# Keys' rotation terms read by ScalarE and multiplied on GpSimd, with a new order of work

## The edit

The two terms of the keys (`read_qk` with `k` = 1) are read from `dve_bank` by ScalarE with the bias added, and GpSimd multiplies both by the table `rope_a` in one product before it adds them; a semaphore `term_ok` orders product and sum. The queries' terms stay on VectorE. `ORDER_A` is replaced: among other moves, `qk` of batch `s + 1` is issued at the end of step `s`, and `cut`, `load`, `rows` and `keep` have other lags and places.

```diff
@@ -229,16 +229,16 @@
 
 
 ORDER_A = [
-    ("qk", 0, 0), ("mT", 2, 0), ("sm", 1, 0), ("rows", 3, 0), ("read_ctxT", 4, 0), ("sm", 1, 1), ("ctxT", 4, 0),
-    ("read_qk", 0, 1), ("cut", 1, 0), ("scale", -1, 0), ("cut", 1, 1), ("qk", 0, 1), ("sm", 1, 2), ("sm", 1, 3),
-    ("pv", 3, 0), ("mT", 2, 1), ("sm", 1, 4), ("proj", 4, 0), ("read_mT", 2, 1), ("rstd2", 5, 0), ("read_proj", 4, 0),
-    ("load", 1, 0), ("sm", 1, 5), ("sm", 1, 6), ("stats2", 4, 0), ("pv", 3, 1), ("aggr2", 4, 0), ("sm", 1, 7),
-    ("ln", -2, 0), ("read_v", 0, 0), ("aggr", -2, 0), ("v", 0, 0), ("sm", 1, 8), ("scale2", 4, 0), ("pv", 3, 2),
-    ("load", 1, 1), ("read_pv", 3, 0), ("sm", 1, 9), ("read_xnT2", 4, 0), ("pv", 3, 3), ("bn", 5, 0), ("xb", 4, 0),
-    ("sm", 1, 10), ("sm", 1, 11), ("read_conv", 4, 0), ("xnT2", 4, 0), ("ctx", 3, 0), ("sm", 1, 12),
-    ("read_xnT", -1, 0), ("rows", 3, 1), ("keep", 5, 0), ("rstd", -1, 0), ("read_ctx", 3, 0), ("conv", 4, 0),
-    ("sm", 1, 13), ("ctx_scale", 3, 0), ("sm", 1, 14), ("read_mT", 1, 0), ("xnT", -1, 0), ("sm", 1, 15),
-    ("cut_max", 2, 0), ("read_qk", -1, 0), ("cut_max", 2, 1),
+    ("sm", 1, 0), ("read_mT", 2, 0), ("read_qk", 0, 1), ("sm", 1, 1), ("mT", 2, 0), ("read_ctxT", 4, 0), ("pv", 3, 0),
+    ("sm", 1, 2), ("ctxT", 4, 0), ("sm", 1, 3), ("read_mT", 2, 1), ("sm", 1, 4), ("read_proj", 4, 0), ("proj", 4, 0),
+    ("mT", 2, 1), ("sm", 1, 5), ("sm", 1, 6), ("pv", 3, 1), ("sm", 1, 7), ("ln", -2, 0), ("stats2", 4, 0),
+    ("aggr2", 4, 0), ("read_v", 0, 0), ("v", 0, 0), ("cut", 0, 0), ("aggr", -2, 0), ("sm", 1, 8), ("sm", 1, 9),
+    ("pv", 3, 2), ("cut_max", 2, 1), ("read_pv", 3, 0), ("pv", 3, 3), ("sm", 1, 10), ("cut", 0, 1), ("scale2", 4, 0),
+    ("read_xnT", -1, 0), ("sm", 1, 11), ("rstd2", 4, 0), ("ctx", 3, 0), ("xnT", -1, 0), ("read_ctx", 3, 0),
+    ("ctx_scale", 3, 0), ("sm", 1, 12), ("read_xnT2", 4, 0), ("sm", 1, 13), ("read_qk", -1, 0), ("xnT2", 4, 0),
+    ("rstd", -2, 0), ("cut_max", 1, 0), ("load", 0, 0), ("qk", -1, 0), ("sm", 1, 14), ("load", 0, 1), ("sm", 1, 15),
+    ("rows", 1, 0), ("xb", 3, 0), ("keep", 4, 0), ("bn", 5, 0), ("read_conv", 4, 0), ("rows", 1, 1), ("conv", 4, 0),
+    ("qk", -1, 1), ("scale", -2, 0),
 ]
 
 DVE_BANK = [("proj", 0), ("qk", 0), ("qk", 1), ("ctx", 0)]
@@ -287,6 +287,7 @@
         norm, norm2 = Norm(ctx, nc, "a_ln"), Norm(ctx, nc, "a_ln2")
         qk_ok = sem("qk_ok")
         cut = sem("cut")
+        term_ok = sem("term_ok")
         parts_ok = sem("parts_ok")
         q_out = sem("q_out")
         k_out = sem("k_out")
@@ -456,6 +457,13 @@
                             nc.scalar.copy(max_rows[:, k, :], act_bank_bf[0:2 * TOP * 4, 0:SEQ]).then_inc(act_read, 1)
                         elif what == "read_xnT":
                             nc.scalar.copy(m.xnT[:], act_bank[:, 0:SEQ]).then_inc(act_read, 1)
+                        elif what == "read_qk" and k == 1:
+                            act.wait_ge(dve_ps, dve_turn(s, lag, source, k) + 1)
+                            need(act, qk_ok, 2 * b)
+                            for i in range(2):
+                                e = nc.scalar.activation(m.rope_terms[:, i, SEQ:2 * SEQ], dve_bank[:, i * SEQ:(i + 1) * SEQ],
+                                                         ACT.Identity, bias=b_qk[:, 2 * i + 1:2 * i + 2])
+                            e.then_inc(dve_read, 1)
                         elif what == "read_ctxT":
                             nc.scalar.copy(ctxT[:], act_bank[:, 0:SEQ]).then_inc(act_read, 1)
                         elif what == "read_xnT2":
@@ -494,8 +502,8 @@
                                 need(dve, nmax_ok, 2 * b + k // 8 - 1)
                             nc.vector.tensor_reduce(nmax[:, k // 8, :, 1 - k % 2, k // 2 % 4], s_bank[:, k % 2], AX.X,
                                                     ALU.max, negate=True).then_inc(max_ok, 1)
-                        elif what == "read_qk":
-                            if k == 0 and b == 0:
+                        elif what == "read_qk" and k == 0:
+                            if b == 0:
                                 dve.wait_ge(m.consts_first, m.n_first)
                                 nc.vector.tensor_copy(m.b_v_wide[:], m.b_v_a[:].broadcast_to([P, P])).then_inc(wide_ok, 1)
                                 dve.wait_ge(dve_ps, 1)
@@ -585,6 +593,10 @@
                             cols = slice(k * SEQ, (k + 1) * SEQ)
                             links = 3 * (2 * b + k)
                             pool.wait_ge(dve_read, dve_turn(s, lag, "qk", k) + 1)
+                            if k == 1:
+                                nc.gpsimd.tensor_tensor(m.rope_terms[:, :, cols], m.rope_terms[:, :, cols], m.rope_a[:],
+                                                        ALU.mult).then_inc(term_ok, 1)
+                                pool.wait_ge(term_ok, b + 1)
                             nc.gpsimd.tensor_tensor(m.qkT[:, cols], m.rope_terms[:, 0, cols], m.rope_terms[:, 1, cols],
                                                     ALU.add).then_inc(qk_ok, 1)
                             need(pool, k_out if k else q_out, 16 * 3 * b)
```

## What the kernel has to compute

```python
# x: [32, 256, 128]; 16 heads of 8
h = layernorm(x)
q, k, v = h @ Wq + bq, h @ Wk + bk, h @ Wv + bv
q, k = rope(q), rope(k)              # x * cos + rot(x) * sin, positions of a 16 x 16 grid
p = softmax(q @ k.T * 8 ** -0.5)     # per head, in float32
x = x + (p @ v) @ Wo + bo
# then: x = x + ffn(layernorm(x)); x = x + attention_b(layernorm(x)); x = x + ffn(layernorm(x))
```

## Where the time went without the edit

| | |
|---|---|
| time, median of 3 runs | 1248.87 us (1246.86 to 1253.2) |
| the profiled execution's own time | 1247.15 us |
| its span | 1245.4 us |
| mean granted TensorE clock | 0.897 |
| TensorE busy in the span | 1016.2 us (82%) |
| VectorE busy | 1046.6 us (84%) |
| ScalarE busy | 910.6 us (73%) |
| GpSimd busy | 757.4 us (61%) |

### One profiled run, no edit

One profiled execution on the slowest core, in us unless ns is written; L12 is line 12 of the kernel. 1 busy time (PEld: TensorE's weight loads), 2 busy tenths in 40 slices (PEclk: granted clock), 3 DMA queues, 4 the chain that ended last, 5 costly groups with the idle time before them and its releaser, 6 DMA issues. The chain is left out here.

```text
span 1245.4 us, 27247 instructions
## 1 busy us (share of the span) xinstructions
PE 1016.2 (82%) x7428; PEld 643.7 (52%) x7428; DVE 1046.6 (84%) x4618; ACT 910.6 (73%) x2541; POOL 757.4 (61%) x1491
## 2 busy tenths in 40 slices
PE   2699999999999999982788888888886377777676
PEld 1245544455545455431676666766664255555554
DVE  3589999999999999823899999999992599999996
ACT  1168888888888888775688888888885666666665
POOL 2556766667766677411588888888885143444444
PEclk9999999999999999985899999999998556677766
DMA  6434444444444444301011111111110121211221
GB/s 192 105 102 124 129 124 121 121 122 121 123 125 124 127 115 129 95 20 56 24 39 58 58 58 48 49 58 58 59 37 26 51 60 48 59 60 59 60 60 33
DMA packets 118494, 100.83 MB, mean 81 GB/s; under 512 B 12151, under 2 KB 109896, under 8 KB 118344
## 3 DMA queue, kind: packets, MB, share of 16 engines
q1 hardware_dynamic: 118344, 99.09, 28.7%
HBM read 47.92 MB, written 46.14 MB: 76 GB/s over the span
## 5 line engine op out<-in xcount | busy, mean ns | idle before, releaser
L495 DVE TENSOR_REDUCE nmax<-s_bank 128x2 f32<-128x512 f32 x512 | 336.2, 684 | 36.5 <-PE s_bank L344 28.0
L443 ACT ACTIVATE probs<-st_bank 128x512 f32<-128x512 f32 x512 | 287.3, 596 | 38.5 <-PE st_bank L337 31.8
L1028 DVE MATCH_REPLACE8 f_left<-f_top,f_left 128x128 f32<-128x128 f32 x768 | 202.7, 274 | 0.0
L337 PE MATMUL st_bank<-q_stack,k_stack 51*128 51x256 bf16 x1024 | 181.3, 275 | 16.4 <-DMA q_stack<-max_rows 5.8
L344 PE MATMUL s_bank<-k_stack,q_stack 48*128 48x256 bf16 x1024 | 186.0, 282 | 10.4 <-DMA k_stack<-stack_hbm 7.1
L1024 DVE MAX8 f_top<-f_left 128x8 f32<-128x128 f32 x768 | 164.6, 275 | 0.0
L372 PE MATMUL pv_bank<-probs,v_aug 128*32 128x256 f32 x2048 | 139.0, 390 | 1.7 <-ACT probs L443 1.7
L937 ACT ACTIVATE f_e_all<-f_logit,f_neg_top 128x128 f32<-128x128 f32 x256 | 99.8, 397 | 53.1 <-POOL f_neg_top L1106 53.0
L1082 POOL TENSOR_TENSOR f_xb<-x,b_ffn 128x256 f32<-128x256 f32 x64 | 46.6, 728 | 142.8 <-PE f_o_bank L851 140.4
L337 PEld LDWEIGHTS st_bank<-q_stack,k_stack 51*128 51x128 bf16 x1024 | 65.3, 94 | 125.3 <-ACT probs L443 74.1
L828 PE MATMUL f_logit_bank<-w_gate,f_xa 65*128 65x256 f32 x256 | 93.8, 502 | 39.9 <-DMA f_xn_f<-xn_hbm 27.8
(11 more groups left out here) (131 smaller groups left out, 2632.4 us busy)
## 6 DMA issues: line engine op xcount, KB each, us to landing
stack_hbm<-parts SPq DMA_DIRECT2D x64, 192.0 KB, 2.1
q_stack<-stack_hbm SPq DMA_DIRECT2D x64, 192.0 KB, 3.3
k_stack<-stack_hbm SPq DMA_DIRECT2D x64, 192.0 KB, 4.1
stack_hbm<-parts SPq DMA_DIRECT2D x64, 128.0 KB, 2.1
xn_hbm<-xn SPq DMA_DIRECT2D x64, 128.0 KB, 1.8
xnT_hbm<-xnT SPq DMA_DIRECT2D x64, 128.0 KB, 1.8
f_xnT_f<-xnT_hbm SPq DMA_DIRECT2D x64, 128.0 KB, 2.3
f_xn_f<-xn_hbm SPq DMA_DIRECT2D x64, 128.0 KB, 2.2
```

The costliest lines, as they stand in the source:

```text
L337: st = nc.tensor.matmul(st_bank[:, (h + w) % RING, i, :], k_stack[at:at + ROWS + TOP, w, h // 2, i * P:(i + 1) * P], q_stack[at:at + ROWS ...
L443: nc.scalar.activation(probs[:, h // 2, h % 2].rearrange("p b c -> p (b c)"), st_bank[:, (h + w) % RING].rearrange("p b c -> p (b c)"), AC ...
L495: nc.vector.tensor_reduce(nmax[:, k // 8, :, 1 - k % 2, k // 2 % 4], s_bank[:, k % 2], AX.X, ALU.max, negate=True).then_inc(max_ok, 1)
L1028: nc.vector.match_replace(row(left[:, v], g), top8[:, g, k, :], row(src, g), LOWEST)\
```

## Measured

Change in run time: +3.2%.

The changed kernel took 1289.75 us (median of 4 runs, 1283.85 to 1290.91), against 1247.86 us before (4 runs, 1244.98 to 1253.2): ratio 1.0324, 95% interval 1.0295 to 1.0353. It is 3.2% slower, where 1239 us had been forecast. The profiled execution took 1289.58 us, its span 1287.8 us.

A forecast was written before the change was run, and what follows sets the result against it. VectorE, 93% busy, was taken as close to the bound, with TensorE close behind. Of 32 x 0.96 = 31 us taken from VectorE, a third, 10 us, was to come off the time before: 1239 us, range 1223 to 1256.

The forecast's parts named there:

- the strongest way to slower: First attention stage: GpSimd's keys 1.5 us later make stack and maxima transfers late, step grows 0.4 us, 1262 us; slower 0.18.
- The gain that was forecast: First attention stage: a third of 31 us goes, 0.31 us a step or 10 us; chance of faster 0.57.
- VectorE's relief of 0.96 us: First attention stage: two of VectorE's four fused products leave each sequence, 2 x 479 ns = 0.96 us.
- the path that the prediction had named: First attention stage: keys' parts 1.5 us later from GpSimd, transfers land late, step grows by 0.4 us; slower 0.18.
- What follows attention a's last row maxima: The other three stages: claimed to keep their code and their time.
- ScalarE's biased read: Keys' terms on ScalarE: two biased reads of a bank, 2 x 469 ns = 0.94 us, making 13.7 us of 15.3.
- GpSimd's product: Keys' terms on GpSimd: a product twice as wide as its 728 ns sum, about 1.45 us, making 12.1 us.
- The remark that TensorE's busy share proves no floor: First attention stage: TensorE's 97% busy share is partly drain that the profile models, so it proves no floor.

## Looking back

### Why the prediction was wrong

**What set the outcome.** The loss comes from the place of one kind of transfer in SyncE's queue, and not from the rotation's new engines. SyncE takes its entries in the order of the list. The new list puts both transfers of row maxima ahead of the writes of the cut queries and keys to HBM. In the changed kernel the queries' parts lay ready for 7.7 us in the sequence looked at, the key stack came late, and TensorE waited for it 42.9 us in the run, where it had been 1.4 us; the step, the time from one sequence to the next, grew from 15.3 to 16.7 us. With those transfers alone put back (the first ahead of the writes, the second behind the loads of the stacks), the changed kernel took 1258.1 us instead of 1289.75. With the keys' terms alone put back on VectorE it stayed at 1288.57 us. The kernel of before, with only its transfer of the second half of the maxima moved ahead of the writes, took 1276.71 us instead of 1247.

**The step that failed** was to take the new order for neutral. The prediction priced the instructions that change engine and said nothing of SyncE's queue, whose entries had got other lags and places in the same diff. It did name late transfers of stacks and maxima as the strongest way to slower, and the kernel went that way. But it laid them to GpSimd, whose product would bring the keys' parts 1.5 us later, and priced them at 0.4 us a step (1262 us), with a chance of 0.18 for any slower outcome. That was the wrong engine: with keys on VectorE and only the new order the loss was just as large. And it was a third of the size: attention a lost 41.2 us, 1.3 us in each of 32 steps.

**The gain that was forecast isn't there either.** The prediction took 0.31 us a step, a third of VectorE's relief of 0.96 us, because VectorE was 93% busy. In no order did the offload (the keys' terms on ScalarE and GpSimd) bring a gain. With it alone, in the old order, the kernel took 1272.27 us, 25 us more than before. In the new order with the transfers of maxima put back it took 1258.1 us with the offload and 1246.13 us without. VectorE's busy share fell by six points there, and the time rose. The maxima are coupled to TensorE by two score buffers, and the less busy VectorE waited longer for TensorE: 33.9 us in 300 us with the offload against 14.9 us without. In the old order what grew was ScalarE's wait for GpSimd's layer-norm shift, from 11.3 to 30.0 us in 300 us, about 1 us a step, which fits the step's growth from 15.3 to 16.2 us. That this wait is the whole of the 25 us was read from the traces and wasn't isolated by a run. The 12 us of the new order aren't the price of the moved instructions alone either: with the second transfer of maxima put between the queries' and the keys' stack writes, the kernel with the offload took 1252.7 us, so part of them was maxima that came late. What is left there against the kernel without the offload, some 7 us, goes with a wait of TensorE for the key stack of 9.4 us in 300 us. This smaller loss may be the path that the prediction had named, the keys' parts later from GpSimd; no run isolates it.

**What held.** What follows attention a's last row maxima kept its time (711.2 and 712.4 us). The single costs were about right or high: ScalarE's biased read 455 ns for 469, GpSimd's product 1.27 us for 1.45 us, since a product twice as wide as the 0.73 us sum took 1.74 times as long. The remark that TensorE's busy share proves no floor held too: at the same step, 15.3 us, TensorE was 97% busy before and 95% in the new order with the transfers put back and the keys on VectorE. The Trainium skill, "Trainium Kernel Development and Optimization", section "Best Practices", has a rule of this kind: the distance to the best possible time is judged by the rate of useful matmul work and the busy share of the weight loads, not by the busy share of the matmuls. The traces agree that the matmuls' share can mislead, as it moved by 2 points between two kernels of one speed; the weight loads' share was no steadier in proportion (50.2 and 51.5%).

**What stays open.** The new order as delivered and the offload together cost no more than the order alone (1289.75 and 1288.57 us), though the offload costs 12 and 25 us in the two other orders that were run with and without it. While the queue holds the parts back, GpSimd's later keys are hidden behind the same wait: that is what the timelines suggest, and no run isolates it.

### What to carry to other kernels

When a diff reorders a list that several engines share, write out the sequence of every in-order queue, that of the transfers above all, and ask of each entry what the entries ahead of it wait for. An entry that isn't urgent and waits for a late event blocks the urgent ones behind it. A queue that has stopped waiting for its producer and waits for something else is the sign to look for. And a high busy share says that taking work from an engine may help; whether it does depends on what the receiving engines make wait behind the new work, since here 0.96 us a step taken from a 93% busy VectorE cost 12 us in one order of work and 25 us in another, and gained nothing in a third.

### What the runs showed of the hardware

Issuing transfers took SyncE a good share of a step. In one sequence of the changed kernel, six stack writes of 64 to 192 KB took 3.00 us of the queue, 0.50 us each, two loads of the queries' or keys' stack 0.86 and 0.77 us, and two transfers of maxima, 6 KB each, 1.48 us, which come twice in a step. With the two stores of `keep` (0.36 and 0.45 us) that adds up to 8.4 us of a step of 16.7 us. From issue to landing a stack write took 1.8 to 2.1 us and a load 3.5 to 4.1 us (medians). The Trainium skill, "DMA: Bandwidth & Descriptors", section "Issuing engines are not separate DMA queues", says that issuing from several engines saves only this time on the sequencer, "which is usually small relative to the DMA itself". Here it was about a tenth of the time to landing for a load and a quarter for a stack write, and it adds up over the 16 transfers of a step; no run here issued them from another engine.

The granted clock of TensorE was 1.00 from 200 to 500 us in the kernel before and in the four kernels in which some stack writes stood ahead of the second transfer of maxima. In the three others, whose maxima stood ahead of all of them, it was 0.95 to 1.00 by windows of 100 us. In short windows of the changed kernel this is a drop to 0.50, the lower of the clock's two levels (1.2 GHz of 2.4), right behind a wait of TensorE for the key stack (a matmul's row, then windows with the busy us of TensorE, its weight loads, VectorE, ScalarE and GpSimd, the clock and the DMA share and GB/s):

```profile
321.07 0.27 PE L338 MATMUL st_bank<-q_stack,k_stack 51*128 51x256 bf16 x1 [2.17 <-DMA k_stack<-stack_hbm]
```

```profile
318.00:320.00 2.00, 0.90 (x4) 0.45 (x3) 1.15 (x3) 1.27 (x4) 1.72 (x4) 1.00 0.69 127
320.00:322.00 2.00, 0.93 (x14) 0.58 (x18) 0.48 (x1) 0.46 (x1) 1.61 (x6) 0.85 0.00 0
322.00:324.00 2.00, 2.00 (x22) 0.95 (x14) 0.81 (x2) 1.70 (x5) 0.64 (x1) 0.50 0.03 8
```

The same stands behind the waits of 2.46 us at 355 us and 2.05 us at 457 us, but behind one of 2.44 us at 374 us the clock stayed at 1.00. The busy share over a whole window tells less: TensorE was 88 to 94% busy in the three kernels with drops, and 92 to 93% in the old order with the offload, at 1.00. From 300 to 500 us of the changed kernel the granted share falls short by 8 us in all (3% and 5% of 100 us), an estimate of the most that the lower clock can have added there. That is a fifth of the 42 us, and the drops in these 200 us all stand behind waits for the key stack; no run separates them from the waits.
